# Where the skip term of a selective scan is added: VectorE's gate in place of ScalarE and TensorE

## The edit

ScalarE no longer scales `xc` by D, and PE no longer transposes the product into `Y`. The gate on DVE becomes three operations: for each half `yg = xc * D + turned y`, then `yg = yg * silu(z)` in place. `xc` is kept in three buffers, since it is now read until the gate; `silu_x` waits for the gate of three sequences back. To make room, `winx` shares the memory of `rs` and `restl` that of `key`, and `id_half` moves to another place.

```diff
+NXC = 3
...
-        xc = sb("xc", [P, 2, NH, L])
+        xc = sb("xc", [P, NXC, NH, L])
...
+        winx = rs[:, 0:2, :].rearrange("p j c -> p (j c)")
...
                 if i == GATE_AT + 2:
-                    wait(pe, s_yg, b.n)
+                    wait(pe, s_sk, NH * b.n)
...
-                    pe.wait_ge(s_xd, NH * b.n + h + 1)
-                    for j in range(TT):
-                        nc.tensor.matmul(Y[:, h, j * P:(j + 1) * P], skip_of(b)[:, h, j * P:(j + 1) * P],
-                                         ident[:, :], is_transpose=True, start=(j == 0), stop=False)
...
-            def skip(b):
-
-                act.wait_ge(s_xc, B if b.last else b.n + 2)
-                for h in range(NH):
-                    nc.scalar.activation(skip_of(b)[:, h, :], xc[:, b.par, h, :], ACT.Identity,
-                                         scale=dsk[:, h:h + 1]).then_inc(s_xd, 1)
...
             def silu_x(b):
                 act.wait_ge(s_cx, 2 * b.n + 2)
-                wait(act, s_y, b.unit(NH) - 2 * NU)
-                nc.scalar.activation(xc[:, b.par, :, :], cx[:, :, :], ACT.Silu).then_inc(s_xc, 1)
+                wait(act, s_yg, b.n - NXC + 1)
+                nc.scalar.activation(xc[:, b.n % NXC, :, :], cx[:, :, :], ACT.Silu).then_inc(s_xc, 1)
...
                     if i == ACT_CONV0 and b.has_two_more:
-                        act.wait_ge(s_y, b.unit(NH))
                         copy_conv(n2, 0, CB[:, :])
...
             def gate(b, buf):
                 dve.wait_ge(s_sz, b.n + 1)
                 dve.wait_ge(s_ty, b.n + 1)
-                nc.vector.tensor_tensor(yg[:, :, :], turned_y(buf), sz[:, b.par, :, :], ALU.mult).then_inc(s_yg, 1)
+                for h in range(NH):
+                    nc.vector.scalar_tensor_tensor(yg[:, h, :], xc[:, b.n % NXC, h, :], dsk[:, h:h + 1],
+                                                   turned_y(buf)[:, h, :], ALU.mult, ALU.add).then_inc(s_sk, 1)
+                dve.wait_ge(s_sk, NH * (b.n + 1))
+                nc.vector.tensor_tensor(yg[:, :, :], yg[:, :, :], sz[:, b.par, :, :], ALU.mult).then_inc(s_yg, 1)
```

More of the change, by code:

```diff
@@ L45 @@
 ACT_UT = 0
-ACT_SKIP = 2
 ACT_DT = 4
@@ L154, in build @@
         win_nat = sb("win_nat", [P, NH, DM])
-        winx = sb("winx", [P, DI])
         winz = sb("winz", [P, DI])
-        id_half = sb("id_half", [P, KR])
         cw = sb("cw", [P, NH, KC])
@@ L201, in build @@
         x1 = sb("x1", [P, NT, XW])
+        id_half = sb("id_half", [P, KR])
         w1_sb = diagb[:, :, :, :, :].rearrange("p g j t s -> p (g j t s)")
@@ L224, in build @@
         x1T = cx
-        skip_of = lambda b: sq[:, 1, :, :] if b.last else cx[:, :, :]
         key8 = sb("key8", [P, NT, NE])
@@ L232, in build @@
         hot = sb("hot", [P, NT, NE])
+        restl = key
         hotb = [sb(f"hotb{i}", [P, NE, b - a], BF16) for i, (a, b) in enumerate(PARTS)]
-        restl = sb("restl", [P, NT, NE])
         carry = [sb(f"carry{i}", [P, NE, b - a]) for i, (a, b) in enumerate(PARTS)]
@@ L329, in build @@
         s_y = sem("y_summed")
-        s_xd = sem("skip_ready")
+        s_sk = sem("skip_added")
         s_yc = sem("y_tokens_copied")
@@ L564, in dt @@
                 for h in halves:
-                    last = nc.tensor.matmul(PJ[:, :], wdtb[:, h, :], xc[:, b.par, h, :],
+                    last = nc.tensor.matmul(PJ[:, :], wdtb[:, h, :], xc[:, b.n % NXC, h, :],
                                             start=(h == 0), stop=(h == NH - 1))
@@ L573, in bc @@
                     last = nc.tensor.matmul(CB[0:96, :], wbc[:, h, :, :].rearrange("p a s -> p (a s)"),
-                                            xc[:, b.par, h, :], start=(h == 0), stop=(h == NH - 1))
+                                            xc[:, b.n % NXC, h, :], start=(h == 0), stop=(h == NH - 1))
                 if NH - 1 in halves:
@@ L644, in y_sum @@
                         last = nc.tensor.matmul(Y[:, h, j * P:(j + 1) * P], hc[:, i % NB4, a, j * P:(j + 1) * P],
-                                                ident[:, :], is_transpose=True, start=False,
+                                                ident[:, :], is_transpose=True, start=(i < NH and a == 0 and j == 0),
                                                 stop=(i >= NU - NH and a == 1 and j == TT - 1))
@@ L1006, in body @@
                         silu_z(b)
-                    if i == ACT_SKIP:
-                        skip(b)
                     if i == ACT_DT:
@@ L1073, in last_body @@
                         u_in(b, s - ACT_UT)
-                    if s == ACT_SKIP:
-                        skip(b)
                     if s == LAST_NORM_IN:
@@ L1490, in make_u @@
                 for h in range(NH):
-                    nc.gpsimd.tensor_tensor(u_by_rows(h), by_rows(delta[:, b.par, h, :]), by_rows(xc[:, b.par, h, :]),
+                    nc.gpsimd.tensor_tensor(u_by_rows(h), by_rows(delta[:, b.par, h, :]), by_rows(xc[:, b.n % NXC, h, :]),
                                             ALU.mult).then_inc(s_u, 1)
```

## The computation

```python
# x: 8 sequences of 512 tokens, 128 channels; D_INNER = 256, D_STATE = 16, D_CONV = 4
x_in, z = split(x @ W_in.T)
x_conv = silu(causal_conv(x_in) + conv_b)                 # xc in the kernel
dt_raw, B_ssm, C_ssm = split(x_conv @ W_xproj.T)
delta = softplus(dt_raw @ W_dt.T + b_dt)
h[t] = exp(delta * A) * h[t-1] + delta * B_ssm * x_conv   # for each of 16 states
y = sum over states (h * C_ssm) + x_conv * D              # x_conv * D is the skip term
y = y * silu(z)                                           # the gate
x = layernorm(x + y @ W_out.T)
# then: each token through the best of 8 experts (gelu MLP), residual, layernorm
```

## Where the time went without the edit

| | before |
|---|---|
| median of 3 runs | 602.33 us (600.41 to 605.23) |
| profiled execution, its own time | 602.11 us |
| its span in the trace | 600.4 us |
| mean granted TensorE clock | 0.931 (1.00 from 150 to 308 us) |
| busy share of the span: PE, DVE, ScalarE (ACT), GpSimd (POOL) | 86%, 75%, 65%, 76% |
| one sequence in the steady stretch | 52.70 us; busy PE 52.1, DVE 47.3, ACT 40.7, POOL 45.0 us |
| skip on ScalarE (L886) | 16 operations, 0.71 us each |
| skip's transposes on PE (L639) | 64 matmuls, four for each half of a sequence |
| gate (L1192) | 8 operations, 1198 to 1225 ns |
| log steps on DVE, all operands in SBUF (L1168) | 128x1024: 1.20 us, the first of four 1.38 to 2.18 us |

### Its profile

One profiled execution on the slowest core, in us unless ns is written; L12 is line 12 of the kernel. 1 busy time (PEld: TensorE's weight loads), 2 busy tenths in 40 slices (PEclk: granted clock), 3 DMA queues, 4 the chain that ended last, 5 costly groups with the idle time before them and its releaser, 6 DMA issues.

```text
span 600.4 us, 12444 instructions
## 1 busy us (share of the span) xinstructions
PE 517.9 (86%) x4511; PEld 416.1 (69%) x4512; DVE 452.5 (75%) x712; ACT 391.4 (65%) x625; POOL 457.7 (76%) x312
## 2 busy tenths in 40 slices
PE   6878999999999999999999998998796401999990
PEld 3446777786777778677777867787685401999990
DVE  4759788988988898898889889985877150466661
ACT  4899598489758858975885897674422110777740
POOL 5248897888887849998798889986576774388884
PEclk9979999999999999999999999998977555899996
DMA  6622352436443965524434342452223112122210
GB/s 214 216 87 76 141 174 91 145 123 198 159 153 129 227 125 182 178 75 144 127 135 145 120 145 75 159 172 76 72 71 144 49 52 67 37 71 70 69 44 4
DMA packets 38342, 71.17 MB, mean 119 GB/s; under 512 B 13438, under 2 KB 24194, under 8 KB 36112
## 3 DMA queue, kind: packets, MB, share of 16 engines
q1 hardware_dynamic: 36016, 66.22, 35.2%
q0 software_dynamic: 2272, 4.24, 2.2%
HBM read 60.92 MB, written 9.97 MB: 118 GB/s over the span
## 4 chain that ended last, share of the span: by engine, by line
PE 51%; ACT 14%; DVE 12%; POOL 10%; issue 10%; DMA 1%; SPq 0%; POOLq 0%; DVEq 0%; ACTq 0%
PE UB L626 16%; PE Y L644 12%; DVE hs L1185 6%; POOL out_dram L1556 6%; ACT da L954 5%; PE PJ L556 4%; PE CB L556 4%; POOL sorted_tokens L1545 3%; PE CB L604 3%; PE PJ L565 2%; ACT ex L906 2%; ACT relu L908 2%; PE Y L639 1%; PE CB L790 1%; ACT ex L913 1%
## 5 line engine op out<-in xcount | busy, mean ns | idle before, releaser
L1484 POOL TENSOR_TENSOR hc<-hs,csb 128x1024 f32<-128x1024 f32 x128 | 322.7, 2536 | 80.1 <-DVE hs L1185 48.5
L1185 DVE TENSOR_TENSOR_SCAN hs<-da,UB 128x512 f32<-128x512 f32 x256 | 293.5, 1201 | 53.3 <-PE UB L626 53.3
L954 ACT ACTIVATE da<-delta,A 128x512 f32<-128x512 f32 x256 | 171.8, 717 | 48.0 <-DVE hs L1185 47.9
L626 PE MATMUL UB<-diagb,uT 64*128 64x128 f32 x2048 | 154.9, 290 | 7.7 <-DVE hs L1185 7.7
L626 PEld LDWEIGHTS UB<-diagb,uT 64*128 64x128 f32 x2048 | 129.5, 188 | 31.5 <-issue 21.0
L644 PE MATMUL Y<-ident,hc 128*128 128x128 f32 x1024 | 136.6, 277 | 4.3 <-POOL hc L1484 4.3
L644 PEld LDWEIGHTS Y<-ident,hc 128*128 128x128 f32 x1024 | 117.1, 143 | 29.6 <-issue 17.8
L1410 DVE SCALAR_TENSOR_TENSOR hs<-Y,hs 128x128 f32<-128x128 f32 x39 | 13.7, 351 | 47.8 <-PE Y L835 40.0
L1556 POOL DMA_INDIRECT out_dram<-hs,num x39 | 40.4, 1036 | 11.1 <-issue 8.9
L919 ACT ACTIVATE sq<-ex,logp 128x1024 f32<-128x1024 f32 x32 | 36.5, 1148 | 12.9 <-DVE sq L1168 12.6
L826 PE MATMUL UB<-hs,da 128*128 128x128 f32 x312 | 43.5, 285 | 0.0
(11 more groups left out here) (193 smaller groups left out, 595.4 us busy)
## 6 DMA issues: line engine op xcount, KB each, us to landing
csb<-C_rows SPq DMA_DIRECT2D x64, 512.0 KB, 3.7
diagb<-B_diagonals SPq DMA_DIRECT2D x15, 1024.0 KB, 6.4
sorted_tokens<-zero SPq DMA_DIRECT2D x1, 2600.0 KB, 18.9
hs<-sorted_tokens SPq DMA_DIRECT2D x40, 65.0 KB, 1.8
B_diagonals<-sz SPq DMA_DIRECT2D x2, 1024.0 KB, 6.3
xtok<-in_x SPq DMA_DIRECT2D x8, 256.0 KB, 3.5
w_sb<-in_w SPq DMA_DIRECT2D x1, 2048.0 KB, 10.2
diagb<-in_w SPq DMA_DIRECT2D x1, 2048.0 KB, 7.7
```

The costliest lines, as they stand in the source:

```text
L626: last = nc.tensor.matmul(token_rows(b.buffer(i), r, j), uT[rows, b.par, j, h, :], diagb[rows, g, j, :, at:at + 2], start=True, stop=True)
L954: nc.scalar.activation(da[:, i % NB4, a, :], delta[:, b.par, h, :], ACT.Exp, scale=A[:, h, 2 * p + a:2 * p + a + 1]).then_inc(s_a, 1)
L1185: nc.vector.tensor_tensor_scan(hs[:, i % NB4, a, :], da[:, i % NB4, a, :], UB[b.buffer(i)][:, :, :, a].rearrange("p j t -> p (j t)"), 0.0, ...
L1484: nc.gpsimd.tensor_tensor(hc[:, i % NB4, :, :], hs[:, i % NB4, :, :], csb[:, p % NCB, :, :], ALU.mult).then_inc(s_hc, 1)
```

## On the chip

The edit cost 0.81% of the run time.

| | before | after |
|---|---|---|
| median | 602.27 us (600.41 to 605.23, 6 runs) | 608.20 us (606.38 to 609.37, 6 runs) |
| ratio of the runs | | 1.0081, 95% interval 1.0051 to 1.0112 |
| profiled execution: own time, span | 602.11, 600.4 us | 609.37, 607.6 us |
| mean granted TensorE clock | 0.931 | 0.922 |

The changed kernel is 0.8% slower. The ratio is taken over all the runs and is not the quotient of the medians, as the single times of the kernel before spread from 600.4 to 605.2 us; so it stands for about 5 us, where the two medians differ by 5.9 us.

A forecast was written before the change was run, and what follows sets the result against it. TensorE's work (busy 52.1 of 52.7 us per sequence) was taken as the bound, except where TensorE waits for VectorE. Terms -1 -1.2 +1.4 +1.4 summed to about +0.6 us, giving 603.0 us, range 595.5 to 608.

The forecast's parts named there:

- About 603 us, between 595.5 and 608, no change beyond 1%: Whole kernel: 603.0 us predicted; chance 0.62 of staying within 1%, 0.22 of faster by over 1%, 0.16 of slower.
- TensorE's saving is real but is given back at the PSUM buffer of unit 9: TensorE gains 1.25 us per sequence, then waits for unit 9's scans before unit 11's matmuls, losing nearly all of it.
- 0 to 0.2 us saved per sequence, about 1 us in six: Steady sequences: what is left of TensorE's 1.25 us after the wait at unit 9's buffer; -1 in the sum.
- The gate grows by 1.3 to 1.5 us: VectorE's gate goes from 1.14 us to about 2.5 us: two additions of 0.67 us each, then a 1.2 us multiplication.
- The strongest way to slower: The SBUF-only multiplication stretches like delta (3.1 us), 2 us more at each of eight gates, about 617 us; slower overall: 0.16.
- The first sequence keeps 1.2 us: First sequence: no gate in it, so the saving from the removed transposes stays whole; -1.2 in the sum.
- The final gate adds 1.4 us: Final gate, 1.24 us on the chain before, grows by 1.4 us; +1.4 in the sum.
- The gate inside the last body costs up to 1.4 us: Last sequence, whose chain runs through VectorE's scans: its gate costs up to as much as the final gate; +1.4 in the sum.

## Looking back

### Why the prediction was right or wrong

The main cause of the outcome: VectorE's new multiplication reads both its tensors from SBUF, so it waits for the GpSimd multiplication in progress, and delta, which used to be the operation that waited, now comes after it. With little else changed but that operand, the sum written back to PSUM and multiplied from there, the kernel took 596.85 us, 0.9912 of the kernel before, where the changed kernel took 608.20 us, 1.0081 of it. At four of the first five gates GpSimd was already at work, and the multiplication ended 1.08 to 1.09 us after GpSimd's operation; at the third gate it started 0.18 us before GpSimd's operation and took 1.22 us. The Trainium skill, "SBUF — State Buffer", section "SBUF: two separate sides", states it as a rule: a VectorE operation with two SBUF inputs and a GpSimd operation that reads SBUF exclude each other for a whole instruction, whichever starts first. The traces agree with it.

The forecast of hardly any change came near, and luck has a part in that: the saving, the price of the gate, the final gate and the clock each came out otherwise than forecast, and in part cancelled.

Point by point:

- *About 603 us, between 595.5 and 608, no change beyond 1%.* The kernel is 0.8% slower than before (0.5 to 1.1%). Its median of 608.20 us lies 0.2 us above the upper bound; a second measurement gave 606.73 us.
- *TensorE's saving is real but is given back at the PSUM buffer of unit 9.* This held. Without the skip anywhere a sequence took 51.89 us instead of 52.66. In the changed kernel TensorE stands until the scans of unit 9 end and starts unit 11's matmuls 0.04 us later, and a sequence takes 52.94 us.
- *0 to 0.2 us saved per sequence, about 1 us in six.* Wrong in sign: +0.28 us per sequence. The step that failed is that the gate would start 1.25 us earlier because TensorE does. Before, VectorE had only two gaps between the first log step and the gate, 0.36 and 0.51 us in one sequence, so it could not follow TensorE by more than those, 0.87 us. With the skip left out everywhere the steady gates had no wait for TensorE left, and a sequence was 0.77 us shorter, not 1.25.
- *The gate grows by 1.3 to 1.5 us.* A little less: from the gate to unit 9's scans it grew from 4.29 to 5.19 us at the fourth gate, by 1.1 us at the first, second and fifth, and by 1.8 us at the third. The sum came near for the wrong reason. I read delta's 3.1 to 3.2 us as its own cost, and added the additions ahead of it. About 2 us of it was a wait for GpSimd, which longer operations ahead of it could have filled for nothing.
- *The strongest way to slower: the multiplication stretches as delta does, 2 us at each of eight gates, 617 us.* It did stretch, to 2.7 us in the median (2.9 us at most). The price was wrong: the wait moved from delta (3.2 to 1.2 us) instead of coming on top, so each steady gate cost about 1 us, not 2. (Eight times 2 us on top of 603 would also be 619 us, not 617.)
- *The first sequence keeps 1.2 us.* In the profile it kept 0.6 us (the first gate starts at 111.25 instead of 111.81 us). A second profile of the same kernel has this gate at 109.74 us, 2.1 us ahead, so single executions do not settle this term.
- *The final gate adds 1.4 us.* It added nothing: from the final gate to the end it was 137.6 us before and 137.5 us after. The gate did take 1.4 us more, but behind it GpSimd's next step for the normalization (`rstd`) stands in line with its indirect writes of the sorted tokens. Before, it had to let two of them pass and started 2.34 us after VectorE's statistics (`mv`); after, one, and it started 1.11 us after them. Before and after:

```profile
469.86 0.23 DVE mv L1212 x2
470.18 0.96 POOL sorted_tokens L1545
471.45 0.95 POOL sorted_tokens L1545
472.43 0.22 POOL rstd L1499
...
478.59 0.23 DVE mv L1199 x2
478.94 0.96 POOL sorted_tokens L1532
479.93 0.22 POOL rstd L1486
```

- *The gate inside the last body costs up to 1.4 us.* The stretch over it and the routing behind it grew by 1.9 us, from 5.75 to 7.67 us: the multiplication took 2.69 us. With the sum in PSUM the stretch took 6.20 us.
- *Left out: the clock.* Behind the sixth gate TensorE stood 2.54 us instead of 1.40 us and came back at a granted clock of 0.57 on average, which cost 1.5 us. The longer wait follows from the longer gate: with the sum in PSUM it was 1.16 us and the clock stayed at 1.00. The fall of the clock does not always follow the wait: in one execution with the last two gates reduced to the one multiplication, the skip left out there, TensorE stood the same 2.54 us, the clock stayed at 1.00, and the stretch was not longer than before. After its wait for ScalarE in the last body TensorE stayed at half clock for 9.7 us instead of 2.8 us, for about 2 us. Why is open: it is there with the sum in PSUM too (about 9 us at 0.50 behind the same wait), and it was not there in one execution that left the skip out (3.2 us) nor in the one with the last two gates reduced (2.7 us).

Of the gap between the changed kernel and the one with the sum in PSUM, the gates of the first six sequences carry 6.75 us: with the sum in PSUM at those six alone the kernel took 599.98 us, where the changed kernel took 606.73 us beside it. That the last two carry the remaining 2.9 us is less sure, as it compares runs of two occasions. The part of each sum that is clock and not wait was not separated.

### What to carry to other kernels

Before adding an operation to VectorE, look at where its operands lie and at what GpSimd does in those microseconds: an operation with two SBUF tensors beside a busy GpSimd costs its wait as well, if it is the first such operation in the row. If one operand comes from PSUM anyway, write the intermediate back to PSUM and read it there; here that turned 0.8% slower into 0.9% faster. An operation that takes 3.2 us in one place and 1.2 us in another is a wait in disguise, so compare it with its shortest instance and set its end beside the ends on the neighbouring engine before you put its length into a sum.

### What the runs showed of the hardware

- VectorE's operations with one SBUF tensor and one PSUM tensor did not wait for GpSimd: 1.22 us for 128x1024 and 0.72 to 0.75 us for 128x512 with a GpSimd operation in progress, written to SBUF or to PSUM.
- The wait is not a share of speed: in all three kernels shown the second operation ended 1.08 or 1.09 us after the first one's end. That is about what such an operation takes by itself: 1.20 us, with the next one starting 1.1 us after it.
- It works the other way round as well. With the sum in PSUM a GpSimd multiplication that takes 2.36 us alone took 3.26 us when VectorE's log step, with two SBUF tensors, had started 0.16 us before it. In the changed kernel one took 3.25 us, as the gate's multiplication had started 0.18 us before it.
- A small operation waits too. Before, the first routing comparison behind the seventh gate (128x192) took 1.35 us; after, with the multiplication ahead of it having taken the wait, 0.36 us.
- The same wait of TensorE, 2.54 us, was followed by a granted clock of 0.54 to 0.57 over the next 3.4 or 3.5 us in three executions and of 1.00 in a fourth; waits of 1.16 to 1.40 us at the same place were followed by 1.00 in all four executions that had them.
